# Second node pass of a graph network: residual sum accumulated in PSUM by identity products, outputs copied by ScalarE, node bias added one pass later

### Which function is being tuned?

```python
h = jnp.maximum(_layernorm(x, axis=-1), 0.0)
x = x + _L1_gnn_ref(h, edge_index, L1_gnn_W, L1_gnn_b)       # delta is added at the start of the second node pass
h = jnp.maximum(_layernorm(x, axis=-1), 0.0)
x = x + _L2_gnn_ref(h, edge_index, edge_attr_32, ...)
#   messages = concat(h[n1], h[n2], edge_features) @ fe_w.T + fe_b
#   sums = segment_sum(softmax(leaky_relu(messages)), n1)
#   z = concat(h, sums) @ fh_w.T + fh_b
h = jnp.maximum(_layernorm(x, axis=-1), 0.0)
x = x + _L3_gnn_ref(h, edge_index, ...)                      # two graph attention convolutions
```

### What does the change do?

In the second node pass `x2` is no longer added to the result by VectorE: four products with the identity (256 columns each) write `x2` into `p_z`, and the eight weight products add to it. ScalarE copies `z` out of PSUM in four pieces; VectorE makes `ends` in one instruction; `xb` is gone. The columns of `node_w` are put in another order for this. Inputs have three buffers, the sum of chunk e+1 is made between `center` and `variance` of chunk e, and the loops are unrolled. The sum into `x2` waits for `z_ready`, which the last weight product sends. The node bias is added in `sums_out_pass` instead: one more VectorE instruction per chunk there (`xs`), and `last_b`, the sum of two biases, in the place of `bias2`.

```diff
--- before.py
+++ after.py
@@ -2043,104 +2043,119 @@
 def gcn_out_pass(nc, S, K, base, delta, W, base_out, ends_out):
     n = "e"
-    pairs = S.CH // 2
+    CH, NL = S.CH, 3
     with Stage(nc) as c:
-        def two(x, shape):
-            return [c.enter_context(nc.sbuf_tensor(f"{n}_{x}{u}", shape, F32)) for u in range(2)]
+        def many(x, shape, count=2):
+            return [c.enter_context(nc.sbuf_tensor(f"{n}_{x}{u}", shape, F32)) for u in range(count)]
         def sem(x):
             return c.counter(f"{n}_{x}")
-        xin, din, x2, xb, h = (two(x, [P, CJ, D]) for x in ("xin", "din", "x2", "xb", "h"))
-        z, ends = two("z", [P, CJ, D]), two("ends", [P, CJ, 2 * MSG])
+        xin, din = many("xin", [P, CJ, D], NL), many("din", [P, CJ, D], NL)
+        x2, h, z, ends = many("x2", [P, CJ, D]), many("h", [P, CJ, D]), many("z", [P, CJ, D]), many("ends", [P, CJ, 2 * MSG])
         p_z = c.enter_context(nc.psum_tensor(f"{n}_p_z", [P, CJ // 4, 2, 256], F32))
         turn = Turner(nc, c, f"{n}_t")
         norm = Norm(nc, c, f"{n}_norm")
-        loaded, stored = ([sem(f"{x}{u}") for u in range(2)] for x in ("loaded", "stored"))
-        own, x2_made, h_made, z_ready, z_made = (sem(x) for x in (
-            "own", "x2_made", "h_made", "z_ready", "z_made"))
-        def product(q, a, b):
-            return p_z[:, :, :, q * EW + a:q * EW + b].rearrange("p v i f -> p (v i) f")
-        def of_pairs(tile, q):
-            return tile[:, :, :].rearrange("p (a q) f -> p a q f", q=2)[:, :, q, :]
+        loaded = [sem(f"loaded{r}") for r in range(NL)]
+        stored_z, stored_e = ([sem(f"{x}{u}") for u in range(2)] for x in ("stored_z", "stored_e"))
+        own, x2_made, h_made, z_ready, ends_made, z_made = (sem(x) for x in (
+            "own", "x2_made", "h_made", "z_ready", "ends_made", "z_made"))
         with nc.Block() as block:
             @block.sync
             def _(sp):
-                def first(c, u, m):
-                    if not (isinstance(c, int) and c < 2):
-                        sp.wait_ge(x2_made, c - 1)
+                for e in range(CH):
+                    r = e % NL
+                    if e >= NL:
+                        sp.wait_ge(x2_made, e - NL + 1)
                     for src, dst in ((base, xin), (delta, din)):
-                        sp.dma_start(dst[u][:, :, :], chunk(S, src, c)).then_inc(loaded[u], 16)
-                skewed(sp, pairs, first, nothing)
+                        sp.dma_start(dst[r][:, :, :], chunk(S, src, e)).then_inc(loaded[r], 16)
             @block.tensor
             def _(pe):
-                def second(c, u, m):
-                    ready(pe, h_made, c)
-                    turn.tensor(pe, K, c, lambda j: h[u][:, 2 * j:2 * j + 2, :].rearrange("p a f -> p (a f)"))
-                    ready(pe, turn.copied, c, 2)
-                    before(pe, z_made, c)
-                    turn.products(pe, lambda j: p_z[:, j // 2, j % 2, 0:2 * EW], W.node_w[:, :], z_ready)
-                skewed(pe, pairs, nothing, second)
+                for e in range(CH):
+                    u = e % 2
+                    pe.wait_ge(h_made, e + 1)
+                    turn.tensor(pe, K, e, lambda j: h[u][:, 2 * j:2 * j + 2, :].rearrange("p a f -> p (a f)"))
+                    pe.wait_ge(x2_made, e + 1)
+                    if e:
+                        pe.wait_ge(ends_made, e)
+                        pe.wait_ge(z_made, 4 * e)
+                    for v in range(CJ // 4):
+                        pe.matmul(p_z[:, v, :, 0:2 * D], K.ident[:, :],
+                                  x2[u][:, 4 * v:4 * v + 4, :].rearrange("p (a q) f -> p a (q f)", q=2),
+                                  start=True, stop=False, skip_group_check=True)
+                    pe.wait_ge(turn.copied, 2 * (e + 1))
+                    for j in range(CJ // 2):
+                        ins = pe.matmul(p_z[:, j // 2, j % 2, 0:2 * EW], turn.out[:, j // (CJ // 4), j % (CJ // 4), :],
+                                        W.node_w[:, :], start=False, stop=True, skip_group_check=True)
+                    ins.then_inc(z_ready, 1)
             @block.scalar
             def _(act):
-                def first(c, u, m):
-                    if not (isinstance(c, int) and c == 0):
-                        turn.scalar(act, c - 1, z_ready)
-                    norm.scalar(act, c)
-                def store(c, u):
-                    ready(act, z_made, c)
-                    for src, dst in ((z, base_out), (ends, ends_out)):
-                        act.dma_start(chunk(S, dst, c), src[u][:, :, :]).then_inc(stored[u], 16)
-                def second(c, u, m):
-                    if not (isinstance(c, int) and c == 0):
-                        store(c - 1, 1 - u)
-                skewed(act, pairs, first, second)
-                turn.scalar(act, S.CH - 1, z_ready)
-                store(S.CH - 1, 1)
+                def take(e):
+                    u = e % 2
+                    act.wait_ge(ends_made, e + 1)
+                    act.dma_start(chunk(S, ends_out, e), ends[u][:, :, :]).then_inc(stored_e[u], 16)
+                    if e >= 2:
+                        act.wait_ge(stored_z[u], 16 * (e // 2))
+                    for v in range(CJ // 4):
+                        act.copy(z[u][:, 4 * v:4 * v + 4, :].rearrange("p (a q) f -> p a (q f)", q=2), p_z[:, v, :, 0:2 * D]
+                                 ).then_inc(z_made, 1)
+                    act.wait_ge(z_made, 4 * (e + 1))
+                    act.dma_start(chunk(S, base_out, e), z[u][:, :, :]).then_inc(stored_z[u], 16)
+                for e in range(CH):
+                    norm.square(act, e)
+                    norm.root(act, e)
+                    if e:
+                        take(e - 1)
+                    turn.scalar(act, e, z_ready)
+                take(CH - 1)
                 for u in range(2):
-                    act.wait_ge(stored[u], 32 * pairs)
+                    act.wait_ge(stored_z[u], 16 * (CH // 2))
+                    act.wait_ge(stored_e[u], 16 * (CH // 2))
             @block.vector
             def _(dve):
-                chain = Chain(dve, own)
-                def first(c, u, m):
-                    ready(dve, loaded[u], m, 32)
-                    dve.tensor_tensor(x2[u][:, :, :], xin[u][:, :, :], din[u][:, :, :], ALU.add).then_inc(x2_made, 1)
-                    ready(dve, x2_made, c)
-                    norm.center(dve, chain.link, c, x2[u][:, :, :])
-                    chain.link(dve.tensor_tensor(xb[u][:, :, :], x2[u][:, :, :], by_node(W.node_b[:, :], D), ALU.add))
-                def normed(c, u, m):
-                    norm.variance(dve, chain.link, c)
-                    norm.normed(dve, chain.link, c, h[u][:, :, :]).then_inc(h_made, 1)
-                    ready(dve, h_made, c)
-                def second(c, u, m):
-                    ready(dve, z_ready, c)
-                    before(dve, stored[u], m, 32)
-                    for q in range(2):
-                        dve.tensor_tensor(of_pairs(z[u], q), product(q, 0, D), of_pairs(xb[u], q), ALU.add)
-                        ins = dve.tensor_tensor(of_pairs(ends[u], q), product(q, D, EW), W.msg_b[:, :].unsqueeze(1)
-                                                .to_broadcast([P, CJ // 2, 2 * MSG]), ALU.add)
-                    ins.then_inc(z_made, 1)
-                    ready(dve, z_made, c)
-                def step(a, b):
-                    on(a, first)
-                    on(a, normed)
-                    on(b, second)
-                interleaved(dve, pairs, step, chain)
+                link = Chain(dve, own).link
+                def inputs(e):
+                    r, u = e % NL, e % 2
+                    dve.wait_ge(loaded[r], 32 * (e // NL + 1))
+                    if e >= 2:
+                        dve.wait_ge(z_ready, e - 1)
+                    dve.tensor_tensor(x2[u][:, :, :], xin[r][:, :, :], din[r][:, :, :], ALU.add).then_inc(x2_made, 1)
+                def put_ends(e):
+                    u = e % 2
+                    dve.wait_ge(z_ready, e + 1)
+                    if e >= 2:
+                        dve.wait_ge(stored_e[u], 16 * (e // 2))
+                    dve.tensor_tensor(ends[u][:, :, :].rearrange("p (a q) f -> p a q f", q=2),
+                                      p_z[:, :, :, 2 * D:2 * EW].rearrange("p v i (q f) -> p (v i) q f", q=2),
+                                      W.msg_b[:, :].unsqueeze(1).unsqueeze(1).to_broadcast([P, CJ // 2, 2, 2 * MSG]), ALU.add
+                                      ).then_inc(ends_made, 1)
+                inputs(0)
+                for e in range(CH):
+                    u = e % 2
+                    dve.wait_ge(x2_made, e + 1)
+                    norm.center(dve, link, e, x2[u][:, :, :])
+                    if e + 1 < CH:
+                        inputs(e + 1)
+                    norm.variance(dve, link, e)
+                    if e:
```

(16 more changed lines are left out.)

### Where does the old version spend its time?

The page is one execution under the profiler, slowest core; times in us unless marked ns, Lnnn a source line. Parts: engine busy times, 40 slices in busy tenths (PEclk is TensorE's granted clock), DMA queues, the critical chain, the costliest instruction groups (busy, mean ns, idle before and its releaser), DMA issues. The chain is left out here.

```text
span 11928.2 us, 131415 instructions
## 1 busy us (share of the span) xinstructions
PE 7549.9 (63%) x34406; PEld 5549.6 (47%) x34406; DVE 7495.4 (63%) x18794; ACT 3204.1 (27%) x5974; POOL 6866.9 (58%) x6374
## 2 busy tenths in 40 slices
PE   3556666664555674332655555558888888887776
PEld 2445555553444452221542222236666566665665
DVE  6978888885666783221973333336666777776665
ACT  0122222222333341000220000016565433332111
POOL 0067777775777205777017777760000677776777
PEclk8777777776666896555666666668888999996555
DMA  5334432221222582111442222222222222232222
GB/s 196 110 116 122 122 109 74 74 72 57 64 63 62 186 303 86 32 33 36 169 141 34 32 34 34 33 43 110 107 108 104 71 69 69 70 71 66 73 75 67
DMA packets 740737, 1042.75 MB, mean 87 GB/s; under 512 B 296012, under 2 KB 435323, under 8 KB 732884
## 3 DMA queue, kind: packets, MB, share of 16 engines
q1 hardware_dynamic: 431188, 598.10, 16.3%
q0 software_dynamic: 251408, 208.17, 8.7%
q10 hardware_dynamic: 57600, 230.22, 4.8%
HBM read 625.43 MB, written 436.10 MB: 89 GB/s over the span
## 5 line engine op out<-in xcount | busy, mean ns | idle before, releaser
L1512 PE MATMUL s2d_p_row<-s2d_at,s2d_hot_turned 128*128 128x208 f16 x3136 | 554.2, 366 | 771.8 <-DVE s2d_found L1676 771.6
L1407 POOL DMA_INDIRECT s2d_ends<-h,index_a x784 | 811.5, 1035 | 238.8 <-issue 238.2
L1884 POOL DMA_INDIRECT m_got<-ends,index_a x784 | 751.0, 958 | 238.8 <-issue 220.2
L1512 PEld LDWEIGHTS s2d_p_row<-s2d_at,s2d_hot_turned 128*128 128x128 f16 x3136 | 419.6, 139 | 880.8 <-issue 445.4
L2299 POOL TENSOR_TENSOR v_hx<-v_x,weights_bias 128x1024 f32<-128x1024 f32 x50 | 117.5, 2350 | 1146.5 <-DMA out_nodes<-v_ob 1137.4
L1315 POOL DMA_INDIRECT gcn_got<-scaled,index_a x392 | 376.9, 962 | 675.3 <-POOLq L64 556.2
L1873 POOL DMA_INDIRECT base<-m_rows,m_target x392 | 655.6, 1672 | 123.7 <-issue 118.9
L1994 DVE TENSOR_TENSOR m_m<-m_p_m,m_got 128x64 f32<-128x64 f32 x98 | 22.0, 225 | 1031.0 <-DMA m_got<-ends,index_a 1031.0
L1941 PE MATMUL m_p_o<-weights_sum_w,m_tot 16*128 16x64 f32 x784 | 187.1, 415 | 647.4 <-ACT m_tot L1968 647.4
L2240 DVE SCALAR_TENSOR_TENSOR v_g<-v_elu_low,v_elu_high 128x512 f32<-128x512 f32 x400 | 351.0, 898 | 347.5 <-ACT v_elu_high L2237 292.9
L1933 PE MATMUL m_p_tot<-m_same,m_factors 128*16 128x512 f32 x784 | 562.4, 885 | 10.6 <-DVE m_factors L2026 9.4
(11 more groups left out here) (515 smaller groups left out, 23497.9 us busy)
## 6 DMA issues: line engine op xcount, KB each, us to landing
hx<-v_hx ACTq DMA_DIRECT2D x50, 1152.0 KB
s2d_fl<-flags_a SPq DMA_DIRECT2D x98, 512.0 KB
d2s_fl<-flags_b SPq DMA_DIRECT2D x98, 512.0 KB, 3.8
tx<-v_tx ACTq DMA_DIRECT2D x50, 528.0 KB
agg_a<-zeros POOLq DMA_DIRECT2D x25, 1040.0 KB, 41.4
agg_b<-fill_b SPq DMA_DIRECT2D x25, 1040.0 KB, 5.4
o_ga<-agg_a SPq DMA_DIRECT2D x50, 520.0 KB
o_gb<-agg_b SPq DMA_DIRECT2D x50, 520.0 KB
```

The lines of the kernel that those rows point to most:

```text
L1407: pool.indirect_dma_start(ends[g % NG][:, k, j, :], None, table, slots_of(index, j, g, k)).then_inc(gathered[g % NG][k], 16)
L1512: ins = pe.matmul(p_row[:, i, 0:S.HI], hot_turned[u][:, j, k * P:(k + 1) * P], at[u][:, w, j, :], start=(w == 0 and j == 0), stop=(w == 1 ...
L1884: pool.indirect_dma_start(got[g % NG][:, k, j, :], None, ends, slots_of(index, 1 - j, g, k)).then_inc(gathered[g % NG], 16)
```

### How fast was the old version?

| quantity | value |
|---|---|
| time, median of 3 (lowest to highest) | 11935.28 us (11933.16 to 11935.51) |
| profiled execution: its own time, its span | 11929.75 us, 11928.2 us |
| busy over the span: TensorE, VectorE, ScalarE, GpSimd | 63%, 63%, 27%, 58% |
| second node pass, first and last product | 5676.4 to 6201.8 us |
| in 240 us of it (5760 to 6000): VectorE, TensorE, ScalarE busy | 220.6, 152.1, 54.7 us |
| last node pass, first and last store of `hx` | 8009.8 to 9269.5 us |
| in 900 us of it (8300 to 9200): VectorE, TensorE, ScalarE busy | 546.2, 784.9, 538.0 us |

### What was expected?

VectorE was taken to bound the second node pass before; afterwards VectorE and TensorE taking turns give 13.1 us per chunk, 50 x 2.3 = +115 us, plus +5 us in the last node pass: 12,055 us, range 11,960 to 12,160.

### Did it help?

Run time went up by 0.78%.

The changed kernel takes 12028.68 us (median of 4 runs, 12025.66 to 12033.11) against 11935.40 us (4 runs): ratio 1.0078, 95% interval 1.0061 to 1.0096, 93 us slower. Its profiled execution has a span of 12026.1 us, 97.9 us over the span before.

| stretch | before, us | after, us | difference |
|---|---|---|---|
| start to the first `x2` of the second node pass | 5665.3 | 5674.6 | +9.3 |
| second node pass, to the first gather of `message_pass` | 544.0 | 626.7 | +82.7 |
| `message_pass`, to the first instruction of the last node pass | 1777.8 | 1783.2 | +5.4 |
| last node pass, to the first gather of the attention | 1306.9 | 1302.7 | -4.2 |
| rest | 2634.2 | 2638.9 | +4.7 |

The account below looks back on a forecast made before the run.

Parts of the forecast that it names:

- The forecast's 7.6 us: Second node pass: VectorE's work per chunk after z, xb and part of ends leave it, from about 10.8 us.
- 2 us per chunk off TensorE's 10.0 us: Second node pass: the clock rises late, so TensorE's longer burst should catch part of full clock, about 2 us.
- 13.1 us per chunk: Second node pass: about 15 us per chunk at half clock, less about 2 us for the clock; +115 us over 50 chunks.
- The 4.8 us of VectorE: Second node pass, from the last product on: sum 1.23, variance about as long plus 0.17, ends 0.69, reciprocal 0.25, h 1.23 us.
- 0.4 us of hand-overs: Second node pass: time per chunk for hand-overs, added to VectorE's and TensorE's parts of the round.
- The 5 us forecast for the last node pass: Last node pass: the new 1.2 us VectorE addition mostly hides in a 1.64 us wait for ScalarE; +5 us.
- The other side: Second node pass: TensorE's burst wholly at full clock, about 10 us halved to 5, chunk 10.2 us, near 11,905 us; faster 0.08.

### Why was the prediction right?

**Main cause: the changed order makes VectorE and TensorE take turns.** The forecast was that the sum for chunk e+1, which needs the buffer that the products of chunk e-1 still read, stands ahead of `h` of chunk e, so that VectorE's way to `h` and TensorE's burst on `h` come one behind the other. That is what happened: in the second node pass VectorE waits 250.8 us for the products and TensorE 260.0 us for `h`, the stage takes 626.7 us instead of 544.0, and no engine is busy for more than 62% of it. Three kernels show it, each given as a ratio to the time of the kernel before. With a third `x2` buffer, which takes the sum out of the loop and leaves every instruction in place, the stage took 434.2 us and the kernel 0.9919. The kernel before with only the order of turns (results of the last chunk ahead of `h`, same instructions) took 1.0122; of the 144.9 us that its stage became longer, 114.6 are TensorE's longer wait for `h`, and 35.7 are slower transposes and products. The changed kernel without its identity products took 1.0083 beside 1.0078, so the added products are not the cost.

**VectorE's relief was real and was not collected.** VectorE's busy time per chunk fell from 220.6/240 x 10.60 = 9.7 us to 133.8/240 x 12.24 = 6.8 us. The forecast's 7.6 us does not follow from its own terms (10.8 less 1.4, 1.2 and about 0.1 is 8.1), but it enters no sum. In the kernel before, VectorE was busy for 92% of the 240 us read, so its relief should pay; in the changed one it waits away what it saved. With the third `x2` buffer it is collected: a chunk takes 8.31 us instead of 10.60.

**The clock's part was forecast in kind, and the sum came out.** I took 2 us per chunk off TensorE's 10.0 us for a clock that rises within the longer burst. The transposes and identity products ran at a granted 0.50 (1.2 GHz) and the weight products behind them at 1.00 (2.4 GHz): 144.0/50 = 2.9 us instead of 248.0/50 = 5.0. The transposes took 97.6/50 = 1.95 us where I took 1.7, the identity products 158.2/50 = 3.2 where I took 3.3, since in some rounds part of them already ran at full clock (mean 567 ns, median 634, lowest 379). Together this is 8.0 us, as forecast, though the two small errors cancel in part. The Trainium skill, page "TensorE: Matmul & The Clock Gate", section "What's actually happening", says that the throttled state is the default and that activity releases it, with two rates, half and full. The windows of one round of the changed kernel agree: 0.50 in the transposes, after 4.7 us of idling, and 1.00 behind the identity products.

**What was mis-sized is the round.** I expected 13.1 us per chunk and +115 us in the stage; it is 12.24 us and +82.7 us. The 4.8 us of VectorE plus 0.4 us of hand-overs measured 4.6 us plus 0.2 in one round, since some instructions begin about 0.1 us before their predecessor's end (sum at 6001.22 for 1.23 us, variance at 6002.36). TensorE was busy for 149.2/240 x 12.24 = 7.6 us per chunk where I took 8.0: in the round read, the second and the third of its groups each begin about 0.2 us before the end of the one ahead. The chunk of the kernel before, from which I counted the loss, is 10.60 us and not 10.8. The 5 us forecast for the last node pass were not lost either: that stage is 4.2 us shorter, and its added 1.2 us instruction went into VectorE's wait for ScalarE, which fell from 206.7 to 162.8 us in 900 us. The whole kernel, 93 us slower where I forecast 120, came nearer to the forecast than the stage did, because in the traces 15 us were lost in stretches that the forecast had at +5 us in all; that much is luck.

**The other side did not come, and the runs show why.** The strongest way to a faster kernel was a TensorE burst at full clock throughout. With the third `x2` buffer, where TensorE waits 2.2 us ahead of a burst, some rounds ran so (transposes 1.09, identity products 1.89, weight products 2.76 us), and the transposes took 57.5/50 = 1.15 us on average. In the changed kernel TensorE waits 4.7 us for `h` ahead of a burst, and the burst begins at half clock again: its transposes took 97.6/50 = 1.95 us on average.

**Open:** +9.3 us ahead of the stage, +5.4 in `message_pass` and +4.7 in the rest of the profiled executions, where instructions are the same but for one small addition in the weight set-up. They lie in stretches of gathers by GpSimd, and no experiment was made on them. The profiles of the four experiments, on the other chip, narrow it. One of them has the code of the kernel before in these stretches and three have the changed kernel's: `message_pass` took 1773.7 us against 1773.3 to 1774.6, and the rest 2644.9 against 2641.0 to 2645.7, so these two differences did not come again. Ahead of the stage it was 5660.6 us against 5665.4 to 5669.7; those 5 to 9 us have no explanation. The last node pass took 1302.2 us against 1293.6 to 1307.0, so 4 or 5 us there cannot be told from the scatter.

### What carries over to other kernels?

When work is taken from the engine that sets the pace, look at where each remaining wait stands in that engine's order: a buffer that the other engine gives back only at its end, asked for ahead of the instruction that this engine needs next, turns overlap into turns. Two engines that both wait about 5 us per chunk for each other and are both some 60% busy were the sign of it in this profile; one more buffer (4 KB per partition here) was worth about 190 us, and the moved work paid only then. The page "Perfetto Trace Analysis" of the Trainium skill, section "Optimization Strategy", says that the same gap repeating on the engine that should be saturated can mean too few buffers. This case agrees: each engine's gap was about 5 us per chunk, and one more `x2` buffer brought it to 2.2 us on TensorE and 1.3 us on VectorE.

### What did the runs show of the hardware?

Taking the added work away from TensorE gave nothing. With the identity products one burst of transposes (1.97 us), identity products (3.57 us) and weight products (2.76 us at a granted clock of 1.00) took 7.9 us; in the same kernel without them the weight products took 5.0 us on average (5.46 us at 0.50 in the round read), and the chunk 12.35 instead of 12.24 us. So in these two kernels the price of a product depends on what TensorE did ahead of it: the weight products grew by 251.4 - 144.0 = 107.4 us and the wait ahead of them by 38.4 us, together 145.8 of the 158.2 us that were removed.
